# Shifting the on-chip tiles h, hid and y by 64 to 320 bytes against the weight tiles in an adaLN block of linear attention and feed-forward

**Profiler page.** How to read it: one execution, slowest core, us unless ns; L and a number is a source line. 1 busy time by engine, 2 the same in 40 slices (tenths; PEclk the granted TensorE clock), 3 DMA queues, 4 the chain that set the end, 5 groups by cost and what they waited for, 6 DMA issues and landing times.

```text
span 2668.6 us, 35461 instructions
## 1 busy us (share of the span) xinstructions
PE 2635.5 (99%) x11544; PEld 2161.2 (81%) x11544; DVE 1795.5 (67%) x2853; ACT 1119.1 (42%) x1823; POOL 744.7 (28%) x685
## 2 busy tenths in 40 slices
PE   8899999999999999998999999999999999999999
PEld 5688888888888888886878888888888888888887
DVE  7999999988999999987654445454544354445442
ACT  7667777777677776765311111111111111111111
POOL 1332112333321123322522232222222222222222
PEclk9999999999999999999999999999999999999999
DMA  5122211111121112134121221112120212022110
GB/s 197 26 49 50 51 36 43 43 45 42 47 51 51 36 43 48 44 94 126 64 75 23 56 63 47 47 31 63 47 63 16 63 50 60 16 63 59 51 32 16
DMA packets 321571, 141.87 MB, mean 53 GB/s; under 512 B 268801, under 2 KB 268929, under 8 KB 321537
## 3 DMA queue, kind: packets, MB, share of 16 engines
q1 hardware_dynamic: 321536, 141.46, 20.2%
HBM read 75.34 MB, written 33.57 MB: 41 GB/s over the span
## 4 chain that ended last, share of the span: by engine, by line
PE 92%; DVE 4%; ACT 1%; issue 1%; DMA 1%; SPq 0%; POOL 0%; DVEq 0%; POOLq 0%; ACTq 0%
PE ps L67 30%; PE ps L69 30%; PE ps L68 30%; DVE mixed_in L1059 1%; PE ps L601 1%; DVE w_lo L1064 1%; DMA part_tile<-in_wmod_t 0%; SPq L1647 0%; PE ps L567 0%; DVE w_lo L152 0%; DMA o<-o_stage 0%; ACT w_hi L146 0%; DVE x2t L1098 0%; DVE turned L1135 0%; DVE w_lo L1079 0%
## 5 line engine op out<-in xcount | busy, mean ns | idle before, releaser
L1899 POOL TENSOR_TENSOR hid_lo<-hid,hid_hi 128x512 fp32r<-128x512 f32 x256 | 379.8, 1484 | 991.2 <-DVE hid_hi L1824 991.2
L1747 ACT ACTIVATE hid<-ps,b 128x512 f32<-128x512 f32 x256 | 176.2, 688 | 1032.9 <-PE ps L69 1032.9
L67 PE MATMUL ps<-w_hi 128*128 128x512 f32 x1520 | 593.7, 391 | 10.5 <-DVE x2t L1090 4.3
L68 PE MATMUL ps<-w_lo,w_hi 128*128 128x512 f32 x1520 | 592.3, 390 | 0.0
L69 PE MATMUL ps<-w_hi,w_lo 128*128 128x512 f32 x1520 | 592.2, 390 | 0.0
L1824 DVE CAST hid_hi<-hid 128x512 fp32r<-128x512 f32 x256 | 109.5, 428 | 708.3 <-PE ps L69 614.8
L67 PE MATMUL ps<-h_hi,w_hi 128*128 128x512 f32 x1024 | 399.3, 390 | 6.7 <-DVE h_lo L1318 2.8
L67 PE MATMUL ps<-w_hi,hid_hi 128*128 128x512 f32 x1024 | 398.7, 389 | 2.6 <-DVE w_lo L152 2.0
L68 PE MATMUL ps<-h_lo,w_hi 128*128 128x512 f32 x1024 | 398.4, 389 | 0.0
L69 PE MATMUL ps<-h_hi,w_lo 128*128 128x512 f32 x1024 | 398.4, 389 | 0.0
L68 PE MATMUL ps<-w_lo,hid_hi 128*128 128x512 f32 x1024 | 398.4, 389 | 0.0
(11 more groups left out here) (135 smaller groups left out, 3406.0 us busy)
## 6 DMA issues: line engine op xcount, KB each, us to landing
x2t<-in_x SPq DMA_DIRECT2D x31, 1024.0 KB, 5.4
o<-o_stage SPq DMA_DIRECT2D x64, 256.0 KB, 2.0
x2t<-turned SPq DMA_DIRECT2D x240, 64.0 KB, 2.3
xn<-o SPq DMA_DIRECT2D x15, 1024.0 KB, 6.2
xn<-hT SPq DMA_DIRECT2D x240, 64.0 KB, 2.3
out<-x2t SPq DMA_DIRECT2D x15, 1024.0 KB, 8.0
w_raw<-in_W SPq DMA_DIRECT2D x8, 1024.0 KB, 6.0
part_tile<-in_wmod_t SPq DMA_DIRECT2D x16, 256.0 KB, 2.6
```

The lines of the kernel that those rows point to most:

```text
L67: pe.matmul(acc, a_hi, b_hi, start=first, stop=False)
L68: pe.matmul(acc, a_hi, b_lo, start=False, stop=False)
L1747: act.activation(hid[:, j % 2], up_bank[j % 2], ACT.Relu, bias=b1[:, j:j + 1])\
L1899: pool.tensor_tensor(hid_lo[:, j % 2], hid[:, j % 2], hid_hi[:, j % 2].bitcast(F32), ALU.subtract).then_inc(hid_lo_set, 1)
```

**Timings so far.**

| quantity | before |
|---|---|
| time, median of 3 runs | 2671.43 us |
| profiled execution | 2670.9 us, span 2668.6 us |
| TensorE (PE) busy, 11544 matmuls | 2635.5 us (99%) |
| weight loads (PEld), 11544 | 2161.2 us (81%) |
| VectorE / ScalarE / GpSimd busy | 1795.5 (67%) / 1119.1 (42%) / 744.7 us (28%) |
| TensorE on the chain that ended last | 92% of the span |
| granted TensorE clock | 0.999 of full |

**Reference program.**

```python
mod = (silu(c) @ wmod).reshape(2, 6, 1, -1)          # sa, ca, ga, sb, cb, gb
ga = (2 * (ga >= 0) - 1) * maximum(abs(ga), 0.25)    # gb likewise
h = layernorm(x) * (1 + ca) + sa
# attention part
xx = shift_by_one_token(h) - h
lin = lambda mix, W: (h + xx * mix) @ W.T             # six projections, 512 x 512
r, g, alpha = sigmoid(lin(x_r, W_r)), sigmoid(lin(x_g, W_g)), sigmoid(lin(x_a, W_a))
decay, k, v = exp(-softplus(lin(x_w, W_w))), tanh(lin(x_k, W_k)), lin(x_v, W_v)
state_t = state_{t-1} * decay_t + (alpha * k * v)_t   # scan over the tokens
m = group_norm(r * state, 16 groups) * gn_w + gn_b
x = x + ga * (m * g @ W_out.T + b_out)
# feed-forward part
h = layernorm(x) * (1 + cb) + sb
x = x + gb * (relu(h @ W1 + b1) @ W2 + b2)            # 512 -> 2048 -> 512
```

**Modification.** Five unused tiles of 16 floats a partition (64 bytes) are given out ahead of tiles in the list, and one more inside each of two overlaid groups. Counted from the weight tiles, everything from `h_hi` on is 64 bytes further, `h_lo` 128, `gates` 128, `hid` and `hid_hi` 192, `hid_lo` 256, `xn` and what lies with it 256, `y_hi` and `y_lo` 320. Sizes, instructions, their order and their waits are as before; `w_hi`, `w_lo`, `in_hi`, `in_lo`, `ident` and `x2t` stay in place.

```diff
     x2t = sb("x2t", [P, 2, SUB, D])
     xt, u = x2t[:, 0], x2t[:, 1]
-    h_hi, h_lo = under_all(nc, ("h_hi", [P, KC, TOK], F32R), ("h_lo", [P, KC, TOK], F32R))
+    sb("space_h", [P, 16])
+    h_hi, _, h_lo = under_all(nc, ("h_hi", [P, KC, TOK], F32R), ("space_h2", [P, 16], F32),
+                              ("h_lo", [P, KC, TOK], F32R))
     decay = sb("decay", [P, KC, TOK])
+    sb("space_gates", [P, 16])
     gates = sb("gates", [P, GATE_RING, TOK])
-    hid, hid_hi, hid_lo = under_all(nc, ("hid", [P, 2, TOK], F32), ("hid_hi", [P, 2, TOK], F32R),
-                                    ("hid_lo", [P, 2, TOK], F32R))
+    sb("space_hid", [P, 16])
+    hid, hid_hi, _, hid_lo = under_all(nc, ("hid", [P, 2, TOK], F32), ("hid_hi", [P, 2, TOK], F32R),
+                                       ("space_hid2", [P, 16], F32), ("hid_lo", [P, 2, TOK], F32R))
     mixed_in = sb("mixed_in", [P, F32_RING, TOK])
     rows_sb = sb("rows_sb", [P, 2, TOK])
     part_tile = sb("part_tile", [P, D])
+    sb("space_part", [P, 16])
     xn = under(nc, "xn", [P, SUB, D])
...
+    sb("space_y", [P, 16])
     y_hi = sb("y_hi", [P, KC, TOK], F32R)
     square = normed = under(nc, "square_normed", [P, KC, TOK])
     y_lo = sb("y_lo", [P, KC, TOK], F32R)
```

**After the run.** Change in run time: +1.3%.

The changed kernel takes 2707.68 us (median of four runs, 2704.89 to 2708.74) against 2670.97 us before: 36.7 us longer, ratio 1.0133 with a 95% interval of 1.0121 to 1.0145. The span of the profiled execution went from 2668.6 to 2702.6 us.

A forecast was written before the change was run, and what follows sets the result against it. The prediction took TensorE to bound the kernel where the change acts; 6912 matmuls with a moved operand times 0 ns left the time before, 2671 us, as the likeliest, range 2655 to 2677 us.

The forecast's parts named there:

- TensorE's step bounds the kernel: Feed-forward part: TensorE is busy without a gap at full granted clock, 226.2 ns a matmul, the 188 ns weight load hidden.
- the six projections of the attention part would not move and 6912 matmuls might: Projections' operands stay put; one operand moves in the output projection (768 matmuls) and the feed-forward's products (6 x 1024).
- The sum of 6912 x 0 ns: Output projection and feed-forward: moving one operand adds nothing to any matmul's step, so the time stays 2671 us.
- The strongest way to the other side: Same matmuls: same-offset reads collide, the shift saves 6 ns of 12.9 ns each, 41 us in all; chance of faster 0.2.
- bound for the slow side: Same matmuls: a shift that creates collisions could cost up to 5 ns each; chance of slower by over 0.2% 0.12.

**Why the prediction was wrong.**

The prediction was 2671 us, no change, in a range of 2655 to 2677 us, with 0.12 for slower by over 0.2%. The kernel took 2707.68 us, 1.33% longer.

**That TensorE's step bounds the kernel** was right. TensorE is busy for 99% of the span before and after, and its busy time grew by 35.8 us where the kernel grew by 36.7.

**That the six projections of the attention part would not move and 6912 matmuls might** was right as well. The projections' step was 226.9 ns before and 227.0 after; the output projection and the feed-forward's two products, up and down, 6911 steps in the trace, have 34.6 us of added steps, the projections 0.2 us.

**The sum of 6912 x 0 ns is the step that failed.** It priced the placement of a matmul's operands at nothing. The prediction saw that all operands lie at one offset before the change and that every step is the same, whatever the role of the tiles. It took that as a sign that placement does not matter. But a kernel in which all placements are alike cannot show what another one costs. In place of 0 ns a matmul became slower by 6.6 ns in output, 4.3 in up and 5.3 in down: 5.0 + 13.3 + 16.3 = 34.6 us.

**The main cause is how the stationary and the moving tile lie against each other modulo 256 bytes.** With every tile, weights included, moved by 64 bytes, the kernel took 2673.33 us against 2673.84 (ratio 0.9997, 0.9987 to 1.0007), and its steps stayed at 226.7 to 226.9 ns. With h moved by 256 bytes and hid by 512 against the weights, their matmuls stayed at 226.7 ns, while those of y, moved by 544 (32 modulo 256), went to 233.2 ns. With h at 128 bytes its matmuls stepped at 232.7 ns. With `w_lo` and all behind it moved by 64 bytes against `w_hi`, the projections, which the change leaves alone, went to 231.1 ns, and the kernel to 2724.83 us, though each tile by itself starts modulo 512 where it does in the kernel before or in the one with everything moved. All offsets that were tried and are not a multiple of 256 cost (32, 64, 128, and the change's mixtures); 256 and 512 were free.

**The strongest way to the other side had the sign reversed.** It held it possible that reads at one offset collide and that the shift wins back 6 ns of the 12.9 ns by which its step of 226.2 ns exceeds its 213.3 ns for streaming 512 columns, ending at 2630 us. No run here shows the 213.3 ns by itself, and the start times put the step at 226.7 ns and not 226.2. The mean step fell below 226.7 ns in no part of any layout tried, so none of them won any of that back. What the rest of the step consists of was not tried. The prediction's bound for the slow side, 5 ns a matmul, would have given 6912 x 5 ns = 35 us, close to what came; it was held to be unlikely and left out of the range. That it comes close is luck: it came from matmuls at 602 us in the attention part that step at 0.23 us before the change, and with all tiles at one offset these are not the effect found here.

**Not every slowed matmul has a misplaced tile.** With h moved by 64 bytes and hid by 256 against the weights, a down behind an up stepped at 224 to 236 ns for some ten matmuls although its own tiles lie well, and a down behind a down at 227 ns from the first. Down paid 11.1 us in that kernel for tiles that up reads. And up's matmuls, all misplaced alike, stepped at 232, 226 and 229 ns in turn. A count of misplaced matmuls times a price therefore gives only the size of the cost.

**What stays open:** which two reads meet. `w_lo` 64 bytes behind `w_hi` makes every pair of a stream and the load for the next matmul match in the projections; with the last two of the three products also exchanged, every pair of a stream and the load for the matmul after the next matches instead. Both times the projections' step stayed near 231 ns (kernels of 2724.83 and 2726.67 us), so neither pair explains it alone; both together could. A matmul's own two operands fit all runs in sign too, though in the trace of the kernel before a weight load ends 0.03 us before its own matmul starts. The state carried along hides the price of a single pair, and no run varied what sets the pattern of three unequal steps.

The Trainium skill, in "SBUF — State Buffer", section "Who interferes with whom", gives TensorE two read ports, one for the moving operand and one for weight loads, and calls them independent; its single rule is that "only the shared port pair causes contention", which is that of VectorE and GpSimd. By it no placement would change a matmul's step. The runs here differ: the output projection's step went from 226.7 to 233.3 ns, and of its operands the change had moved only the stationary tiles against the moving weights. Here the measurement decides.

**What to carry to other kernels.**

Where TensorE is the bound and matmuls follow each other without a gap, each with its own weight load, keep the starts of all tiles that it reads, stationary and moving, hi and lo, equal modulo 256 bytes; here other layouts cost 3 to 8 ns of a step of 226.7 ns (means over output, up or down). Nothing but fp32r matmuls of 128x128 by 512 was tried, and no shift under 32 bytes. An odd-sized tile, such as one padded by a column, ahead of the operands can break that, so look at the running sum of sizes when a tile is added, and compare matmuls per stretch before and after. A uniform row in a profile says that all cases in it are alike, not that what they share does no harm or good: a factor that never varies needs a run in which it does.

**What the runs showed of the hardware that was not expected.**

- The step of a 128x128 by 512 fp32r matmul with a weight load each time was 226.7 ns with all tiles alike modulo 256 bytes, and 230.1 to 234.3 ns on average over output, up or down in the layouts with their own offset at 32, 64, 128, 192 or 320 bytes.
- The effect is exact: with the same offsets of stationary less moving tile modulo 256, two different loops gave the same twelve steps (228 235 232, 233 231 226, 233 241 235, 229 231 236 ns), in 14 blocks to within 1 ns.
- The same distance did not cost the same everywhere: with the moving tile alone 64 bytes ahead (up, h at 64) the steps settled at 232, 226, 229 ns, a mean of 229; with the stationary tile alone 320 bytes ahead, 64 modulo 256, output stepped at 233.3 ns. Sign and loop differ between the two, and no run separates them.
- A disturbed stream came back to the even step only after up to some ten matmuls with well placed tiles.
- The recorded duration of a weight load does not show any of it: 188 ns before, and 188 ns for h's after the change.
